# Mixture-of-experts kernel: resident weights addressed in bytes, and output products of 512 and 256 columns

## The edit

The resident weights are also seen as bytes, and a weight block's place is given as expert x bytes of an expert + a constant, with the result read as float16. In `output` the high and low parts of a second-layer block lie side by side, and one product of 512 columns takes both: the main part is summed in columns 0 to 255 of the bank, the cross part (high activations x low weights) in columns 256 to 511. The product with the low activations still adds to the first half. ScalarE scales the cross part into `yx`, and VectorE scales the main part and adds `yx`, after the low part of the tile's second half; `output` of the next tile waits for that sum.

```diff
+EXPERT = 2 * 2 * (W1 + W2)
...
+        yx = sb("yx", [P, D])
...
+        YX = YB[:, D:2 * D]
...
+            wbytes = wall[:, :, :].bitcast(U8).rearrange("p e n -> p (e n)")
+
             def weights(i, at, n):
-                return wall[:, bass.ds(experts[i], 1), at:at + n].rearrange("p o n -> p (o n)")
+                return wbytes[:, bass.ds(experts[i] * EXPERT + 2 * at, 2 * n)].bitcast(F16)
...
                 for m4 in range(4):
                     w = 2 * W1 + (4 * a + m4) * 2 * D
-                    pe.matmul(Y, gh[q][:, m4, :], weights(i, w, D), start=(a == 0 and m4 == 0), stop=False)
-                    pe.matmul(Y, gh[q][:, m4, :], weights(i, w + D, D), start=False, stop=False)
+
+                    pe.matmul(YB[:, :], gh[q][:, m4, :], weights(i, w, 2 * D), start=(a == 0 and m4 == 0), stop=False)
                     mm = pe.matmul(Y, gl[q][:, m4, :], weights(i, w, D), start=False, stop=(a == 1 and m4 == 3))
...
             def weigh(i):                                     # ScalarE
                 act.wait_ge(s_m2, 2 * i + 2)
                 act.wait_ge(s_cw, i + 1)
-                after(act, s_oa, 16 * (i - YO + 1))
-                act.activation(yo[i % YO][:, :], Y, ACT.Copy, scale=cw[i % RW][:, :]).then_inc(s_yo, 1)
+                after(act, s_yo, i)
+                act.activation(yx[:, :], YX, ACT.Copy, scale=cw[i % RW][:, :]).then_inc(s_yx, 1)
...
+            def weigh(i):                                     # VectorE
+                dve.wait_ge(s_yx, i + 1)
+                after(dve, s_oa, 16 * (i - YO + 1))
+                dve.scalar_tensor_tensor(yo[i % YO][:, :], Y, cw[i % RW][:, :], yx[:, :], ALU.mult, ALU.add
+                                         ).then_inc(s_yo, 1)
...
                     if live(i):
                         low(i, 1)
+                    if live(i - 1):
+                        weigh(i - 1)
```

More of the change, by code:

```diff
@@ L10 @@
 AX = mybir.AxisListType
-F32, F16, BF16, I32 = mybir.dt.float32, mybir.dt.float16, mybir.dt.bfloat16, mybir.dt.int32
+F32, F16, BF16 = mybir.dt.float32, mybir.dt.float16, mybir.dt.bfloat16
+I32, U8 = mybir.dt.int32, mybir.dt.uint8
 P = 128
@@ L309, in build @@
         s_cw = sem("row_weight")
+        s_yx = sem("out_cross_weighed")
         s_yo = sem("out_ready")
```

## The program it belongs to

```python
def reference(x, ctx, ...):                       # x, ctx: 32 x 128 x 256, float32
    x = x + xattn(layernorm(x), ctx, ctx, ...)    # 4 heads of 64, gated, causal in each 128
    x = x + ffn(layernorm(x), router_w, w1, w2)
    return x

def ffn(x, router_w, w1, w2):                     # 4096 tokens, 8 experts, the best 2 of each token
    xf = x.reshape(-1, 256)
    top_w, top_i = top_k(softmax(xf @ router_w.T), 2)
    top_w = top_w / sum(top_w)
    comb = sum_k top_w[k] * one_hot(top_i[k], 8)
    h = gelu(einsum('nc,ech->enh', xf, w1))       # 256 -> 1024
    y = einsum('enh,ehc->enc', h, w2)             # 1024 -> 256
    return einsum('ne,enc->nc', comb, y)
```

## Where the time went without the edit

| | before |
|---|---|
| time, median of 3 (lowest to highest) | 861.25 us (857.67 to 861.74) |
| the profiled execution: own time, span | 862.74 us, 860.9 us |
| TensorE products, busy | 696.7 us (81%), x6453 |
| VectorE, ScalarE, GpSimd busy | 343.2 (40%), 346.1 (40%), 263.9 us (31%) |
| granted TensorE clock, mean; at 720:760 | 0.95; 1.00 |
| TensorE busy at 720:760 (tiles alone) | 39.34 of 40 us |
| transposes of one tile to those of the next, tail | about 7.15 us |
| starts of successive output products, tail | 0.11 us apart |
| chain that ended last, by engine | PE 76%, issue 10%, POOL 4%, ACT 4%, DVE 3% |

### One profiled run, no edit

The page is one execution under the profiler, slowest core; times in us unless marked ns, Lnnn a source line. Parts: engine busy times, 40 slices in busy tenths (PEclk is TensorE's granted clock), DMA queues, the critical chain, the costliest instruction groups (busy, mean ns, idle before and its releaser), DMA issues.

```text
span 860.9 us, 20554 instructions
## 1 busy us (share of the span) xinstructions
PE 696.7 (81%) x6453; PEld 567.6 (66%) x6453; DVE 343.2 (40%) x1061; ACT 346.1 (40%) x686; POOL 263.9 (31%) x198
## 2 busy tenths in 40 slices
PE   3391762947978997799789978996896999999995
PEld 3361551646766876687668766875784777777773
DVE  1636534545327432733373236343533322222220
ACT  2443433315434643454345433553442344344342
POOL 0204044051244325331543153324334122222222
PEclk9999999999998998999899889998997999999998
DMA  9794122032233313331333212222324222222211
GB/s 316 248 364 159 49 68 80 1 128 68 42 106 70 74 26 109 78 65 24 112 80 46 45 57 57 46 55 59 63 43 109 46 42 37 37 38 39 39 26 20
DMA packets 44238, 68.23 MB, mean 79 GB/s; under 512 B 4832, under 2 KB 35808, under 8 KB 44000
## 3 DMA queue, kind: packets, MB, share of 16 engines
q1 hardware_dynamic: 30848, 49.09, 18.2%
q0 software_dynamic: 13296, 17.83, 12.3%
HBM read 44.89 MB, written 23.35 MB: 79 GB/s over the span
## 4 chain that ended last, share of the span: by engine, by line
PE 76%; issue 10%; POOL 4%; ACT 4%; DVE 3%; DMA 1%; SPq 0%; ACTq 0%; POOLq 0%; DVEq 0%
PE bank L641 14%; PE bank L643 10%; PE bank L654 9%; PE bank L642 8%; PE bank L655 8%; PE bank L656 8%; PE bank L485 5%; PE bank L555 3%; PE bank L540 3%; PE bank L607 2%; PE bank L527 2%; PE bank L583 2%; POOL rows L1327 2%; POOL hrs L1314 1%; PE bank L472 1%
## 5 line engine op out<-in xcount | busy, mean ns | idle before, releaser
L641 PE MATMUL bank<-xT,wall 128*128 128x128 f16 x1136 | 246.7, 231 | 29.9 <-issue 26.2
L643 PE MATMUL bank<-xT,wall 128*128 128x128 f16 x1136 | 247.9, 232 | 8.7 <-issue 8.6
L642 PE MATMUL bank<-xT,wall 128*128 128x128 f16 x1136 | 242.0, 227 | 9.8 <-issue 9.8
L809 ACT ACTIVATE ffn<-bank 128x512 f32<-128x512 f32 x142 | 84.8, 597 | 298.0 <-PE bank L643 240.8
L1337 POOL DMA_INDIRECT out<-yo,dst x71 | 117.2, 1651 | 276.7 <-ACT yo L824 203.5
L654 PE MATMUL bank<-wall,ffn 128*128 x568 | 162.3, 286 | 2.1 <-issue 1.1
L655 PE MATMUL bank<-wall,ffn 128*128 x568 | 162.1, 285 | 1.3 <-issue 1.3
L641 PEld LDWEIGHTS bank<-xT,wall 128*128 x1136 | 114.7, 101 | 71.8 <-issue 51.3
L1167 DVE TENSOR_TENSOR gl<-ffn 128x512 f16<-128x512 f32 x94 | 65.0, 691 | 234.7 <-ACT ffn L811 127.5
L643 PEld LDWEIGHTS bank<-xT,wall 128*128 x1136 | 114.0, 100 | 23.9 <-issue 12.5
L642 PEld LDWEIGHTS bank<-xT,wall 128*128 x1136 | 116.0, 102 | 9.3 <-issue 8.7
(11 more groups left out here) (140 smaller groups left out, 906.7 us busy)
## 6 DMA issues: line engine op xcount, KB each, us to landing
wall<-in_w SPq DMA_DIRECT2D x15, 1024.0 KB, 12.1
xrow<-rows SPq DMA_DIRECT2D x71, 130.0 KB
xin<-in_x SPq DMA_DIRECT2D x8, 512.0 KB, 4.2
kT<-in_ctx_t SPq DMA_DIRECT2D x8, 512.0 KB, 3.9
ctn<-in_ctx SPq DMA_DIRECT2D x8, 512.0 KB, 4.4
xres<-in_x SPq DMA_DIRECT2D x8, 512.0 KB
out<-xres SPq DMA_DIRECT2D x8, 512.0 KB, 2.9
rows<-in_const_pad SPq DMA_DIRECT2D x9, 130.0 KB, 9.8
```

Source lines behind the costliest of these rows:

```text
L641: pe.matmul(o, hi, xT[i % XT][:, c, :], start=(c == 0), stop=False)
L642: pe.matmul(o, hi, xT[i % XT][:, CK + c, :], start=False, stop=False)
L643: mm = pe.matmul(o, lo, xT[i % XT][:, c, :], start=False, stop=(c == CK - 1))
L809: act.activation(gf[a], HB[a][:, :], ACT.Gelu, scale=1.0 / WSCALE).then_inc(s_gf, 1)
```

## A guess before measuring

TensorE was taken to be fed too slowly by the sequencer's address work. Cheaper addresses (0.3 us) and the wide product (0.3 to 0.4 us) were taken as 0.65 us a tile, 46 us over 71 tiles: 861 - 46 = 815 us, range 780 to 850.

## Measured

The kernel now needs 7.3% less time.

| | before | after |
|---|---|---|
| time, median of 10 (lowest to highest) | 861.13 us (857.42 to 865.79) | 798.08 us (793.27 to 804.01) |
| ratio, 95% interval | | 0.9273 (0.9241 to 0.9305) |
| span of the profiled execution | 860.9 us | 794.9 us |
| tile period in the tail (mean of the last 22) | 7.24 us | 5.75 us |

The kernel is 7.3% faster. The mean period of 7.24 us is above the 7.15 us read before the change because one tile in eight takes some 0.5 us longer. First the page after: busy time and instructions by engine, then the costliest groups that answer to `hidden`, `output` and the scaling.

A forecast was written before the change was run, and what follows sets the result against it.

The forecast's parts named there:

- The ceiling: Hidden groups: at most 250 - 170 = 80 ns on every group, 1.28 us a tile, 91 us over 71 tiles.
- The cheaper address: Hidden groups: two addresses each go from 46 to 36 ns, 20 ns a group, 0.3 us a tile of 16 groups.
- the lone operation seen before: Address register work: one addition is assumed to cost what a lone operation was recorded at, 36 ns against 46 ns fused.
- The wide product: Output blocks: a load and product less per group, sequencer further ahead, more hidden groups queued; another 0.3 to 0.4 us a tile.
- 46 us foreseen: Whole kernel: 0.65 us of the 7.15 us tile, over 71 tiles, and nothing before 200 us.
- The added work: VectorE's 256-wide operation, about 420 ns a tile, 30 us in all, not by itself on the path; tenths of a microsecond spare.
- The feared stall: Mixed steps: VectorE's router and norm queue delays the sum, TensorE stalls 0.3 us a tile, about 880 us; slower given 0.07.

## Afterwards

### Why the prediction was right, and where its terms were off

**The outcome, and its main cause.** The kernel went from 861.13 to 798.08 us because the run-time addresses of weight blocks take less of TensorE's sequencer. Before, a tile needed 48 of them, each a fused register operation recorded at 46 ns (1136 at line 641, 1136 at 643, 568 at 654 and 568 at 655, over 71 tiles), and in the tail these operations started 124 ns apart. With all addresses fixed and every product and load kept, none of the 3408 operations was left, the kernel took 0.904 of its time and a tile in the tail 5.53 us instead of 7.24 us; so the products and loads weren't the limit in the tail before; the addresses were. The change takes away 8 of the 48 (2840 operations are left over 71 tiles) and makes the other 40 cheaper: their operations start 112 to 113 ns apart.

**What bounds the kernel.** The prediction said that TensorE is busy but fed too slowly, by the sequencer's work on addresses: groups of three hidden products started every 250 ns where queued ones ran at 170 ns. This was right, and fixed addresses showed it: all groups at 170 ns (308 of 308 in the last 22 tiles). The ceiling was wrong: the prediction allowed at most 80 ns on each of 16 hidden groups, 1.28 us a tile, and the change gave 1.49 us in the tail, fixed addresses 1.71 us. It counted the hidden addresses alone, and those of the output blocks cost the sequencer as much (124 ns from one operation to the next in both).

**The cheaper address.** The prediction gave it 10 ns each, 32 hidden addresses, 0.3 us a tile. With the byte address alone a tile took 0.55 us less and the kernel 0.971 of its time. Two sizes were off. One addition was recorded at 32 ns, not the 36 ns of the lone operation seen before, and the gain in the tail was 11 ns each. And the 16 addresses of the output blocks were left out, because output products start at their own pace (a group takes 330 ns, its two address operations 248 ns from start to start); but the sequencer's time in an output block isn't lost, it is a head start on the hidden block behind. The trace before shows it: the eight address operations of an output block started every 124 ns, from 701.73 to 702.60 us, while its products started from 701.84 to 703.06 us. The saving is 48 x 11 ns.

**The wide product.** The prediction gave it 0.3 to 0.4 us a tile, for a load and a product less in each output group. It was 1.04 us a tile, 0.949 of the kernel's time alone: this is the term that was mis-sized, by a factor of three. That the sequencer gets further ahead and more hidden groups start queued was right (in the last 22 tiles 35 of 308 hidden groups started 170 ns behind the one before in the kernel before, 215 with the wide product alone, 264 in the kernel after); the reason named, the load and the product that fall away, was the wrong one. With the same eight addresses a tile fixed and all loads and products kept, the gain was as large (0.948, 1.02 us a tile). So the wide product paid by sharing an address between the main and the cross part, which were two. In the run of the wide product alone TensorE waited only 1.9 us for the added sum, too little to hide a gain from the loads and products. The step that was off was to count the load and the product that fall away and not the address that falls with them. Its price isn't the recorded 46 ns either, but 127 ns, and the timeline of the kernel before said so: a group of two addresses and six instructions took 250 ns, that is 125 ns an address with the instructions free. By the starts in the trace before, 124 ns lie between one address operation and the next: 46 ns recorded, 50 ns until the load that uses the address starts, 28 ns until the next operation, in hidden groups that were not queued ahead. What the sequencer does in the last two no run here shows.

**The sum.** One line now carries the five kernels with run-time addresses, in the tail: 1.14 us + 48 x 127 ns = 7.24 us before; 11 ns off each gives 6.70 us; 40 at 127 ns gives 6.22 us. Its three numbers are fitted to the kernel before (7.24 us), the byte address alone (6.70 us) and the fixed cross addresses (6.22 us). The other two kernels test it: the wide product alone should also take 6.22 us and took 6.20 us; 40 addresses at 116 ns give 5.78 us, and the kernel after has 5.75 us. The 5.53 us with all addresses fixed is close below, so all addresses that are left would be worth about 0.22 us a tile (5.75 - 5.53, an estimate).

**Why 46 us foreseen and 63 us measured is closer than the terms.** The prediction took 0.65 us for each of 71 tiles. In the last 26 tile periods the gain was 39.8 us, 1.53 us a tile (1.46 us without one period, 17.5 us before and 14.2 us after, in which TensorE sat idle between single products). In the 44 before them it was 24.1 us, 0.55 us a tile, as there only some tiles wait for addresses: in one step of eight, before, tile periods were 16.4, 10.35, 14.7, 10.9, 9.1, 7.6, 7.6 and 7.7 us, and after 16.2, 10.3, 15.2, 10.6, 8.5, 6.4, 6.4 and 7.2 us. The first four hardly moved, and in the same step with all addresses fixed they were 18.0, 10.3, 13.6 and 10.6 us, so something other than addresses bounds them; that it is the attention work between the blocks was not tested. A term too small and a stretch taken too widely partly cancelled, so that the total came out nearer than its terms is luck.

**The added work.** The prediction said that VectorE's sum, foreseen at 420 ns and measured at 484 ns, would not be on the path, with some tenths of a microsecond to spare. TensorE waited for it once in 71 tiles, 1.3 us. The kernel with fixed cross addresses and no such sum was no faster than the one with the wide product and the sum (0.948, 0.949). The feared stall of 0.3 us a tile in the mixed steps didn't come.

### What to carry to other kernels

Where a matmul's operand is addressed by a register, read the starts of products and count the addresses between them. Where the products don't start at the pace they keep without addresses, the time of a group divided by its addresses estimates the price of one; here 250 ns / 2 = 125 ns, for an operation recorded at 46 ns. Then save addresses before instructions: let two products share a block, lay out side by side what the same stationary operand multiplies so that one wide product takes both, and hoist the multiplication so that each address is one addition (1.02 to 1.04 us a tile here for 8 addresses less, 0.55 us for 48 additions in place of fused operations). Count the addresses of blocks whose products already start at their own pace too, since the time saved there is a head start for the block behind: fixing 8 addresses of the output blocks gave 1.02 us a tile, and 212 of 308 hidden groups of the last 22 tiles then started 170 ns behind the one before, against 35.

### What the runs showed of the hardware that was not expected

- A run-time address cost 127 ns of the tail's tile ((7.24 - 6.22) us / 8) where its fused operation was recorded at 46 ns; one with an addition recorded at 32 ns was 11 ns cheaper (116 ns), so only 11 ns of the price went away with the fused operation. The starts of the operations in the traces say the same: 124 ns apart for the fused operation, 112 to 113 ns for the addition.
- Eight loads and eight 256-column products a tile more or less changed nothing that shows (0.948 against 0.949, 6.22 against 6.20 us a tile in the tail), with the same columns in both kernels.
- The sequencer ran ahead of the products: the hidden block whose products start at 701.19 us in the kernel after had its first register operation at 700.48 us, 0.7 us before. There, behind an output block, 18 hidden products in a row started 56 ns apart (701.19 to 702.14 us), though three of them need two additions, which start 112 to 113 ns apart (about 225 ns).
